# Two of 125 gathered columns fetched row by row from SyncE in a graph attention kernel

**Profiler page.** How to read it: one execution, slowest core, us unless ns; L and a number is a source line. 1 busy time by engine, 2 the same in 40 slices (tenths; PEclk the granted TensorE clock), 3 DMA queues, 4 the chain that set the end, 5 groups by cost and what they waited for, 6 DMA issues and landing times. The chain is left out here.

```text
span 18097.3 us, 46740 instructions
## 1 busy us (share of the span) xinstructions
PE 286.6 (2%) x1224; PEld 237.3 (1%) x1224; DVE 6074.9 (34%) x6902; ACT 3527.7 (19%) x3242; POOL 13142.4 (73%) x13531
## 2 busy tenths in 40 slices
PE   1000000000001000000001000000001000000000
PEld 1000000000001000000001000000001000000000
DVE  1433333336982222222221222222221222222223
ACT  0211111113541111111111111111111111111111
POOL 6777777775347777777777777777777777777776
DMA  7333333334541222222221222222221222222222
GB/s 297 92 79 82 79 82 79 82 79 141 194 170 41 56 58 56 57 56 58 56 58 36 56 57 56 58 56 58 55 58 38 55 56 58 56 58 56 58 56 51
DMA packets 598128, 1347.98 MB, mean 74 GB/s; under 512 B 238800, under 2 KB 259217, under 8 KB 597473
## 3 DMA queue, kind: packets, MB, share of 16 engines
q0 software_dynamic: 428640, 459.97, 15.6%
q1 hardware_dynamic: 169472, 887.87, 13.1%
HBM read 679.96 MB, written 666.95 MB: 74 GB/s over the span
## 5 line engine op out<-in xcount | busy, mean ns | idle before, releaser
L440 POOL DMA_INDIRECT rows<-table,ring_ids x12500 | 11800.7, 944 | 3829.4 <-issue 3808.8
L1097 DVE TENSOR_TENSOR logit<-rows,alpha_e 128x50 f32<-128x50 f32 x375 | 93.5, 249 | 6676.1 <-DMA rows<-table,ring_ids 6676.1
L666 ACT ACTIVATE banks<-exps 128x825 f32<-128x825 f32 x750 | 618.1, 857 | 7126.2 <-DVE exps L1115 7126.2
L1122 DVE TENSOR_TENSOR_SCAN S<-banks,X 128x1716 f32<-128x1716 f32 x375 | 1399.3, 3731 | 28.4
L1118 DVE TENSOR_TENSOR X<-rows,banks 128x1600 f32<-128x1600 f32 x375 | 1120.1, 2987 | 755.5 <-ACT X L669 755.5
L674 ACT COPY stage_rows<-S 128x1650 f32<-128x1650 f32 x375 | 1233.4, 3289 | 0.0
L920 DVE TENSOR_TENSOR z<-rows,banks 128x1600 f32<-128x1600 f32 x125 | 373.0, 2984 | 1223.6 <-DMA rows<-table,ring_ids 1220.9
L634 ACT ACTIVATE z<-z 128x1600 f32<-128x1600 f32 x125 | 192.1, 1537 | 2114.3 <-DVE z L920 2114.3
L673 ACT COPY stage_rows<-run_max 128x50 f32<-128x50 f32 x375 | 88.7, 236 | 2633.0 <-DVE S L1122 2633.0
L912 DVE COPY X<-banks 128x64 f32<-128x64 f32 x125 | 34.8, 278 | 1435.2 <-ACT X L630 1435.2
L440 POOL DMA_INDIRECT node_rows<-sums,end_ring x392 | 387.3, 988 | 127.1 <-issue 119.3
(11 more groups left out here) (217 smaller groups left out, 3318.4 us busy)
## 6 DMA issues: line engine op xcount, KB each, us to landing
sums<-stage_rows SPq DMA_DIRECT2D x438, 850.0 KB, 3.6
rows<-table,ring_ids POOLq DMA_INDIRECT x12500
conv_dst<-z SPq DMA_DIRECT2D x25, 4000.0 KB, 26.4
ein<-conv_dst SPq DMA_DIRECT2D x125, 800.0 KB, 4.3
msgs<-z SPq DMA_DIRECT2D x125, 800.0 KB, 3.6
sums<-rows SPq DMA_DIRECT2D x62, 850.0 KB, 3.8
ein<-msgs SPq DMA_DIRECT2D x63, 800.0 KB, 5.3
rows<-msgs SPq DMA_DIRECT2D x62, 800.0 KB, 5.1
```

Source lines behind the costliest of these rows:

```text
L440: return pool.indirect_dma_start(out=out_, out_offset=None, in_=table_, in_offset=at(col))
L666: nc.scalar.activation(FP4[:, h, :, 1:J1], exps[:, 0, h, None, :].to_broadcast([P, CH + 1, J]), ACT.Exp)
L1122: v.tensor_tensor_scan(S[:, :], FP, X[:, :], 0.0, ALU.mult, ALU.add).then_inc(gat_sum, 1)
```

**Starting point.**

| what | value |
|---|---|
| time, median of 3 runs | 18130.08 us (18129.78 to 18131.93) |
| the profiled execution | 18099.03 us, span 18097.3 us |
| GpSimd busy | 13142.4 us, 73% of the span |
| VectorE busy | 6074.9 us, 34% |
| ScalarE busy | 3527.7 us, 19% |
| TensorE busy | 286.6 us, 2% |
| DMA | 1347.98 MB, mean 74 GB/s |

**Task.**

```python
def gat_layer(x, src, dst, Ws, Wd, a_s, a_d, b):
    n = x.shape[0]
    xs = (x @ Ws).reshape(n, H, C)          # H = 2 heads, C = 32
    xd = (x @ Wd).reshape(n, H, C)
    al_s = jnp.einsum('nhc,hc->nh', xs, a_s)
    al_d = jnp.einsum('nhc,hc->nh', xd, a_d)
    e = jax.nn.leaky_relu(al_s[src] + al_d[dst], negative_slope=0.2)
    m = jax.ops.segment_max(e, dst, num_segments=n)
    ex = jnp.exp(e - m[dst])
    den = jax.ops.segment_sum(ex, dst, num_segments=n)
    alpha = ex / den[dst]
    msg = xs[src] * alpha[:, :, None]
    out = jax.ops.segment_sum(msg, dst, num_segments=n)
    return out.reshape(n, H * C) + b
```

**Modification.** The ids of the last column of slots 0 and 2, for every turn, are laid in rows of a DRAM tensor `row_ids` at the start. In turns 0 to 23 of a pass SyncE fetches those two columns for the next turn: after each slot's store it loads three or four groups of 16 ids into registers, and issues one transfer of 272 bytes per id. GpSimd fetches all 125 columns in the first turn of a pass and 123 in the others. VectorE waits for both kinds of columns in slots 0 and 2.

```diff
--- before.py
+++ after.py
@@ -45,6 +45,10 @@
 BN_EPS, LN_EPS = 1e-5, 1e-5
 SLOPE0, SLOPE1 = 0.3, 0.2
 ONE_STEP = J * 16
+BY_ROW = (0, 2)
+RG = 16
+ROW_GROUPS = (3, 3, 3, 3, 4)
+PASS_STEPS = ONE_STEP + (ITER - 1) * (J - 1) * 16
 
 
 def build(nc, x, src, dst, W0, b0, gamma, beta, Ws, Wd, a_s, a_d, bias, out):
@@ -71,6 +75,7 @@
         conv_dst = dram("conv_dst", (E + NPAD, C))
         gat_dst = dram("gat_dst", (E + NPAD, 2))
         msgs = dram("msgs", (CHUNKS, P, C * J))
+        row_ids = dram("row_ids", (2 * ITER, P), i32)
 
 
         src_ids = sb("src_ids", [P, EPP + JI], i32)
@@ -220,6 +225,9 @@
         conv_gathered = [sem(f"conv_gathered{k}") for k in range(SLOTS)]
         gat_gathered = [sem(f"gat_gathered{k}") for k in range(SLOTS)]
         ein_loaded, msgs_stored = sem("ein_loaded"), sem("msgs_stored")
+        ids_turned = sem("ids_turned")
+        rows_landed = [sem(f"rows_landed{k}") for k in range(2)]
+        rows_here = [sem(f"rows_here{k}") for k in range(2)]
         sums_stored = [sem(f"sums_stored{k}") for k in range(2)]
         msgs_loaded = [sem(f"msgs_loaded{k}") for k in range(2)]
         terms_loaded = [sem(f"terms_loaded{k}") for k in range(2)]
@@ -291,6 +299,10 @@
                 sp.dma_start(t[:, :], v.partition_broadcast(P)).then_inc(in_w0, 16)
             sp.dma_start(src_ids[:, 0:EPP], src.rearrange("(p j) -> p j", j=EPP)).then_inc(in_src, 16)
             sp.dma_start(src_ids[:, EPP:EPP + JI], src.rearrange("(p j) -> p j", j=EPP)[:, 0:JI]).then_inc(in_src, 16)
+            with nc.allow_non_contiguous_dma(reason="ids of whole columns, one per partition, laid in rows"):
+                for n, b in enumerate(BY_ROW):
+                    sp.dma_start(row_ids.rearrange("(i n) p -> n p i", n=2)[n],
+                                 src.rearrange("(p i b j) -> b j p i", i=ITER, b=SLOTS, j=J)[b, J - 1]).then_inc(ids_turned, 16)
             for l in range(LAYERS):
                 sp.dma_start(ws[:, l, :], Ws[l]).then_inc(in_w, 16)
                 sp.dma_start(wd[:, l, :], Wd[l]).then_inc(in_w, 16)
@@ -402,13 +414,40 @@
             sums_are_stored(1, CHUNKS // 2)
             sums_are_stored(0, CHUNKS // 2 + 1)
 
+            def fetch_rows(it, g):
+
+                n = g // (P // RG)
+                first = g % (P // RG) * RG
+                _, picked = nc.values_load_multi_w_load_instructions(
+                    row_ids[bass.ds(2 * (it + 1) + n, 1), first:first + RG], engines=(mybir.EngineType.SP,),
+                    min_val=0, max_val=N - 1, skip_runtime_bounds_check_because="ids of nodes lie in 0..N-1")
+                for i, node in enumerate(picked):
+                    sp.dma_start(slot_rows[first + i:first + i + 1, BY_ROW[n], J - 1, :],
+                                 table[bass.ds(node, 1), :]).then_inc(rows_landed[n], 16)
+
+            def rows_are_here(n):
+                sp.wait_ge(rows_landed[n], 16 * P)
+                sp.sem_clear(rows_landed[n])
+                sp.sem_inc(rows_here[n], 1)
+
+            def fetch_step(L, it, b):
+
+                done = sum(ROW_GROUPS[:b])
+                for g in range(done, done + ROW_GROUPS[b]):
+                    if g == P // RG:
+                        rows_are_here(0)
+                    if g % (P // RG) == 0:
+                        held(slot_ready, (L + 1) * CHUNKS + (it + 1) * SLOTS + BY_ROW[g // (P // RG)] + 1)
+                    fetch_rows(it, g)
+
             def gat_layer(L):
                 write_table(1, (L + 1) * PAIRS)
                 held(firsts_gathered, 16 * (L + 2))
                 with nc.allow_non_contiguous_dma(reason="two values per partition"):
                     sp.dma_start(gatd_p[:, 0:1, :].rearrange("p a r -> p (a r)"), first_rows[:, C + 2:ROW]).then_inc(firsts_written, 16)
                 held(firsts_written, 16 * (L + 2))
-                with sp.Fori(0, ITER) as it:
+
+                def turn(it, fetching):
                     held(alpha_free, L * ITER + it + 1)
                     sp.dma_start(alpha_raw[:, :, :], gatd_p[:, bass.ds(it * JI, JI), :]).then_inc(alpha_loaded, 16)
                     for b in range(SLOTS):
@@ -416,7 +455,18 @@
                         store_sums(K, it * JI + b * J, 0)
 
                         sums_are_stored(0, K + 1 - CHUNKS // 2)
-
+                        if fetching:
+                            fetch_step(L, it, b)
+                    if fetching:
+                        rows_are_here(1)
+
+                with sp.Fori(0, ITER - 1) as it:
+                    turn(it, True)
+                turn(ITER - 1, False)
+
+            sp.wait_ge(ids_turned, 32)
+            for n in range(2):
+                sp.sem_inc(rows_here[n], 1)
             with sp.Fori(0, LAYERS) as L:
                 gat_layer(L)
 
@@ -476,13 +526,13 @@
 
                 gather(first_rows[:, 0:width], source, first_ids[:, 0:1]).then_inc(firsts_gathered, 16)
 
-            def edge_turn(gathered, K0, it):
+            def edge_turn(gathered, K0, it, by_row=()):
 
 
                 for b in range(SLOTS):
                     pool.wait_ge(slot_ready, K0 + it * SLOTS + b + 1)
                     pool.sem_inc(pool_turn, 1)
-                    for j in range(J):
+                    for j in range(J - (b in by_row)):
                         gather(slot_rows[:, b, j, :], table, ring_ids[:, b * J + j:b * J + j + 1])\
                             .then_inc(gathered[b], 16)
 
@@ -556,8 +606,9 @@
                     scatter_alphas(PAIRS - 1, k)
                 table_done((L + 2) * PAIRS)
                 gather_firsts(table, ROW)
-                with pool.Fori(0, ITER) as it:
-                    edge_turn(gat_gathered, (L + 1) * CHUNKS, it)
+                edge_turn(gat_gathered, (L + 1) * CHUNKS, 0)
+                with pool.Fori(1, ITER) as it:
+                    edge_turn(gat_gathered, (L + 1) * CHUNKS, it, BY_ROW)
             complete_first_rows(LAYERS)
             with pool.Fori(0, PAIRS) as it:
                 for k in range(2):
@@ -1093,7 +1144,12 @@
                     dve.drain()
                     for b in range(SLOTS):
                         K = L * CHUNKS + it * SLOTS + b
-                        dve.wait_ge(gat_gathered[b], ONE_STEP * (L * ITER + it + 1))
+                        if b in BY_ROW:
+                            dve.wait_ge(gat_gathered[b], L * PASS_STEPS + it * (ONE_STEP - 16) + ONE_STEP)
+                            dve.sem_inc(dve_turn, 1)
+                            dve.wait_ge(rows_here[BY_ROW.index(b)], L * (ITER - 1) + it + 1)
+                        else:
+                            dve.wait_ge(gat_gathered[b], ONE_STEP * (L * ITER + it + 1))
                         v.tensor_tensor(logit0[:, :, :], slot_rows[:, b, :, C:C + 2].rearrange("p j h -> p h j"),
                                         alpha_e[:, :, 1 + b * J:1 + (b + 1) * J], ALU.add)
                         dve.drain()
```

**After the run.** Change in run time: +18.7%.

The kernel became slower by 18.7%: 21524.18 us (median of 4 runs, 21511.09 to 21543.37) against 18129.93 us, ratio 1.1873 with a 95% interval of 1.1852 to 1.1893. The loss is 3394 us.

A forecast was written before the change was run, and what follows sets the result against it. SyncE was to bound the turn: rows 113, stores, waits and alpha load 23, id loads 35, about 171 us, 14.3 us above before. Over 72 turns 1030 us are lost, giving 19160 us, range 17930 to 20900.

The forecast's parts named there:

- That GpSimd sets the pace before, and that dropping 144 gathers can save 180 us at most: Attention passes: VectorE waits for GpSimd's gathers, 1.25 us each; two fewer in 24 turns of three passes save at most 180 us.
- That SyncE's rate and not its order decides: SyncE's queue: rows are wanted a turn later, but work longer than the 153.8 us of 123 gathers sets the turn.
- 256 rows at 0.44 us, 113 us: SyncE's row transfers per turn: 0.25 us to issue plus 0.19 us between transfers with a register address, 113 us in all.
- 16 loads of ids at 2.2 us, 35 us: SyncE's id loads per turn, 16 ids each from DRAM, put at the 2.2 us of the small load, 35 us.
- Stores, landings and the terms' load, 23 us: SyncE's other work per turn: five stores at 3.6 us, two row waits at 2.2 us and the alpha load, 23 us.
- The likeliest case: SyncE's turn of about 171 us exceeds the former turn by 14.3 us; 1030 us lost, 19160 us; slower 0.57.
- The opposite case: Rows at 0.30 us and a group's ids at 1.4 us hide SyncE's 122 us behind 123 gathers: 17950 us; faster 0.39.

**Why the prediction had the direction but not the size.**

The main cause of the loss: SyncE, which loads the ids and issues a transfer for each row, needs 206.4 us for a turn, one step after the other, where 123 gathers take 153.8 us and the turn of before took 156.1 us. That SyncE is the limit is shown by taking its work away piece by piece: with only 12 of each 16 rows fetched the kernel took 19535.67 us, with the destination terms of a turn loaded during the turn before 20161.48 us, with 16 ids loaded once and all rows fetched from them 17974.39 us, and with one column instead of two 18053.79 us, against 21524.18 us as changed and 18130 us before.

The prediction forecast slower, 19160 us with a range to 20900 us; the measured 21524 us lies above the range. The direction was no safe result of its sum, which lay 14.3 us above the turn of before, less than either of the two errors below (17 and 18 us); both made the kernel slower. Step by step:

- **That GpSimd sets the pace before, and that dropping 144 gathers can save 180 us at most: right.** With the id loads of the turns left out the turn fell to 154.1 us, and 158 us of the 180 were saved.
- **That SyncE's rate and not its order decides: half right, and this is one step that failed.** The prediction said that SyncE has slack of order, as a slot's rows are wanted a turn later. It has for the rows, but not for the destination terms. SyncE asks for those at the start of a turn, which now means after its last row; VectorE waits for them (101.7 us in the turn looked at), and then the whole first slot has to be computed and staged while SyncE waits 18.0 us. Nothing stood in the sum for it. With the terms loaded during the turn before, the wait was gone and the kernel took 1363 us less, 18.9 us a turn.
- **256 rows at 0.44 us, 113 us: right to some per cent.** A row is a register move, an address and a transfer of 225 ns. In the turn looked at, the five stretches in which rows are issued add up to 144.9 us and hold 11 loads of ids; without these, at 3.3 us, 109 us are left, 0.42 us a row. Leaving out 64 rows gave 0.43 us for one.
- **16 loads of ids at 2.2 us, 35 us: mis-sized, the other step that failed.** A load of a group of 16 ids is two loads in the trace, first of a pointer (1.11 us) and then of the 16 ids (1.96 us). With both left out the turn fell by 52.3 us, 3.3 us for a group. The prediction took one load where there are two that follow one another. The Trainium skill, "Runtime: NRT & Kernel Launch", section "Instruction fetch mechanics", states about 200 ns for each register loaded; from that, 51 us for 256 ids is an estimate. The total comes near, but the trace does not agree on the way: it has 0.12 us for an id (1.96 us for 16), and the rest of a group is the pointer.
- **Stores, landings and the terms' load, 23 us: right in kind.** Five waits for stores took 16.1 us and two for rows 2.0 us.
- **Laying out the ids at the start: not in the sum, and small.** The attention passes began 28 us later than before.

So 171 us were forecast for SyncE's turn and 206.4 us measured. Of the 35 us between them 17 are the loads and 18 the wait for the first staging; smaller differences cancel (rows and waits for landings took some 9 us less, and about 9 us more are left over for the issue of stores, semaphores and branches). The likeliest case had 14.3 us a turn too much, and there were 50.3: small errors in a sum that stands close to its threshold are large in the loss. The range assumed that the terms listed were all there are.

The opposite case, SyncE hidden and 180 us saved, needed about 52 us less than SyncE takes. It came near with the ids loaded once, 17974 us against the 17950 us named, but by another way than the one the prediction named: a row still cost 0.42 us and not 0.30, and the loads of ids were gone and not merely cheap.

**What to carry to other kernels.**

Before work is moved to an engine that looks idle, read how long its queue waits in one period: SyncE waited 134.6 of 156 us, and that is the budget, less every wait that stays or that the new order brings. Then look at what else that queue does at the seams of a period: a small load that is issued after the new work instead of during the old wait puts the start of the next period behind it. And a fetch by single rows is dear in issue: 128 rows took SyncE some 54 us, and their ids some 26 us more, where one gather of 128 rows takes GpSimd 1.25 us, so it pays only as far as it is hidden.

**What the runs showed of the hardware.**

A load of ids from a place in DRAM that is only known at run time was a chain of two register loads, 1.11 us for the pointer and 1.96 us for 16 ids, so that the group cost 3.3 us with the gaps.

The queue that fetches instructions moved 674 packets and 5.52 MB after against 15 packets and 0.12 MB before. With 64 rows a turn left out, which shortens SyncE's program alone, it moved 599: 75 packets less for 72 turns, which fits an unrolled turn of SyncE that is fetched anew each time. With the ids loaded once the queue moved 671 packets, in a kernel that is faster than the one before the change, so these fetches alone do not make it slower; what they cost within SyncE's turn was not measured. The line in the page's queues (packets, MB, share of 16 engines), first after and then with 64 rows a turn left out:

```profile
q14 instruction: 674, 5.52, 0.1%
```

```profile
q14 instruction: 599, 4.91, 0.1%
```

The 18432 single-row transfers did not lengthen GpSimd's gather instructions measurably: 946 ns against 944 ns.
